# One-hot matrices through DMA and a VectorE comparison; key spreads and expert gating on ScalarE

## What was changed

The index goes to DRAM as 80 rows of 128; two DMAs for each half of the samples read each row back broadcast over 64 partitions, and one VectorE instruction per half compares it with the partition's number, in place. The 320 spreading matmuls, their weights and the Relu evictions go. One half's one-hots have one buffer for all tiles. ScalarE makes the block-diagonal keys of a1 and a2 in four pieces each, and gates the eight experts in eight; for the last three tiles VectorE sums them by halves. DEFER and LEAD have new values throughout, and so have some costs.

```diff
-    *[s for h in range(2) for u in range(5) for s in (
-        (f"g0_eq{5 * h + u}", PE, ["g0_idxTc"] + [f"g0_sam{n}" for n in range(4 * h)], f"M g0_eq{5 * h + u}"),
-        (f"g0_hot{5 * h + u}", ACTE, [f"g0_eq{5 * h + u}", "g0_table"]))],
+    ("g0_idxs", SP, ["g0_idxTc"]),
+    ("g0_wide0", SP, ["g0_idxs", "g0_table"]), ("g0_hot0", DVE, ["g0_wide0"]),
+    ("g0_wide1", SP, ["g0_idxs"]), ("g0_hot1", DVE, ["g0_wide1"]),
...
-    ("f1_y", PE, ["f1_p"], "S f1_y"), ("f1_mix", DVE, ["f1_y", "f1_gates"]),
+    ("f1_y", PE, ["f1_p"], "S f1_y"), ("f1_mix", ACTE, ["f1_y", "f1_gates"]),
...
-LEAD = 4050
+LEAD = 0
...
+    "g0_hot1": (800, 880), "g0_hot0": (800, 880),
+    "a1_kbd": (1180, 1290),
+    "a2_kbd": (1400, 1500),
+    "f1_mix": (1900, 2000),
+    "g0_wide0": (200, 5000), "g0_wide1": (200, 5000), "f1_total": (1500, 1590),
...
+                def store_index(t):
+                    sp.wait_ge(*done("g0_idxTc", t))
+                    sp.dma_start(idx_rows[t], idxT[t]).then_inc(idx_stored[t % G_SLOTS], 16)
+
+                def widen_index(c, t):
+
+                    sp.wait_ge(idx_stored[t % G_SLOTS], 16 * (t // G_SLOTS + 1))
+                    if c == 0:
+                        sp.wait_ge(table_filled[t % G_SLOTS], 64 * (t // G_SLOTS + 1))
+                    elif t:
+                        for n in range(4, HP):
+                            sp.wait_ge(*filled(f"g0_sam{n}", t - 1))
+                    for h, r in on_partition_halves():
+                        rows = idx_rows[t, 40 * h + 20 * c:40 * h + 20 * c + 20, :].rearrange("m q -> (m q)")
+                        sp.dma_start(onehot[t][c][r, :].bitcast(F16), rows.partition_broadcast(S)).then_inc(
+                            wide1_loaded if c else wide0_loaded[t % G_SLOTS], 16)
...
+                def keys_wide(t):
+
+                    act.wait_ge(*filled("a1_k", t))
+                    act.wait_ge(*done("w_half", 0))
+                    ps = slot("a1_k", t)
+                    for c in range(2):
+                        for h in range(2):
+                            ins = act.activation(kbd_wide[t][:, c, h, :], ps[:, c * P:(c + 1) * P], ACT.Copy, scale=half2[:, h:h + 1])
+                    ins.then_inc(did["a1_kbd"], 1)
+
+                def context_keys_by_head(t):
+
+                    act.wait_ge(*filled("a2_k", t))
+                    act.wait_ge(*done("w_bias", 0))
+                    act.wait_ge(*done("f0_add", t))
+                    ps = slot("a2_k", t)
+                    for h in range(4):
+                        ins = act.activation(kbd[t][:, h, :], ps[:, 0:P], ACT.Identity, scale=W["within4"][:, h:h + 1],
+                                             bias=a2_bkm[:, h:h + 1])
+                    ins.then_inc(did["a2_kbd"], 1)
...
+                def gate_experts(t):
+
+                    act.wait_ge(*done("f1_gates", t))
+                    act.wait_ge(*filled("f1_y", t))
+                    y = slot("f1_y", t).rearrange("p (e d) -> p e d", e=E)
+                    for e in range(E):
+                        ins = act.activation(gated[t][:, e, :], y[:, e, :], ACT.Copy, scale=gates[t][:, e:e + 1])
+                    ins.then_inc(did["f1_mix"], 1)
...
+                def total_experts(t):
+
+                    dve.wait_ge(*done("f1_mix", t))
+                    y = gated[t]
+                    link(dve.tensor_tensor(y[:, 0:4, :], y[:, 0:4, :], y[:, 4:8, :], ALU.add))
+                    link(dve.tensor_tensor(y[:, 0:2, :], y[:, 0:2, :], y[:, 2:4, :], ALU.add))
+                    link(dve.tensor_tensor(hbuf[t], x[t], y[:, 0, :], ALU.add))
+                    dve.tensor_tensor(hbuf[t], hbuf[t], y[:, 1, :], ALU.add).then_inc(did["f1_total"], 1)
...
+                def onehots(c, t):
+
+                    dve.wait_ge(*((wide1_loaded, 32 * (t + 1)) if c else (wide0_loaded[t % G_SLOTS], 32 * (t // G_SLOTS + 1))))
+                    dve.tensor_scalar(onehot[t][c], onehot[t][c].bitcast(F16), float(S // 2), W["query_pos"], ALU.add,
+                                      ALU.is_equal).then_inc(did[f"g0_hot{c}"], 1)
```

More of the change, by code:

```diff
@@ L71, in slices @@
     return [(pack, at, min(at + width, columns)) for at in range(0, columns, width)]
-LATE_LOADS = [("spread", 0, 20 * P)] + slices(3, 400) + slices(4, 400)
+LATE_LOADS = slices(3, 400) + slices(4, 400)
 LAST_LOAD = {pack: n for n, (pack, _, _) in enumerate(LATE_LOADS)}
@@ L94, in attention_steps @@
                   ("a1_q", PE, ["a1_xTc"], "M a1_q"), ("a1_qc", ACTE, ["a1_q"]),
-                  ("a1_k", PE, ["a1_xTc"], "M a1_k"), ("a1_kbd", DVE, ["a1_k"])]
+                  ("a1_k", PE, ["a1_xTc"], "M a1_k"), ("a1_kbd", ACTE, ["a1_k"])]
     else:
@@ L98, in attention_steps @@
                   ("a2_q", PE, ["a2_xTc"], "M a2_q"), ("a2_qm", ACTE, ["a2_q"]),
-                  ("a2_k", PE, ["c_xTc", "f0_add"], "M a2_k"), ("a2_kbd", DVE, ["a2_k"])]
+                  ("a2_k", PE, ["c_xTc", "f0_add"], "M a2_k"), ("a2_kbd", ACTE, ["a2_k"])]
     v_needs = {"a0": [], "a1": ["a1_xTc"], "a2": ["a0_norm", "c_xTc"]}[l]
@@ L135 @@
     ("g0_abs", ACTE, ["g0_index"]), ("g0_hat", ACTE, ["g0_abs"]),
-    *[s for h in range(2) for u in range(5) for s in (
-        (f"g0_eq{5 * h + u}", PE, ["g0_idxTc"] + [f"g0_sam{n}" for n in range(4 * h)], f"M g0_eq{5 * h + u}"),
-        (f"g0_hot{5 * h + u}", ACTE, [f"g0_eq{5 * h + u}", "g0_table"]))],
+    ("g0_idxs", SP, ["g0_idxTc"]),
+    ("g0_wide0", SP, ["g0_idxs", "g0_table"]), ("g0_hot0", DVE, ["g0_wide0"]),
+    ("g0_wide1", SP, ["g0_idxs"]), ("g0_hot1", DVE, ["g0_wide1"]),
     *[s for n in range(HP) for s in (
-        (f"g0_sam{n}", PE, [f"g0_hot{5 * (n // 4) + u}" for u in range(5)], f"M g0_sam{n}"),
+        (f"g0_sam{n}", PE, ["g0_hot0", "g0_hot1"][:n // 4 + 1], f"M g0_sam{n}"),
         (f"g0_samc{n}", ACTE, [f"g0_sam{n}"]))],
@@ L239, in all_steps @@
         steps[("a2_qm", t)][2].append(("w_bias", 0))
+        steps[("a2_kbd", t)][2].append(("w_bias", 0))
         steps[("a1_k", t)][2].append(("w_upc", 0))
@@ L258, in all_steps @@
         steps[("a2_k", t)][2].append(("w_load", LAST_LOAD[4]))
-        steps[("g0_eq0", t)][2].append(("w_load", 0))
+        if t:
+            steps[("g0_wide1", t)][2].extend((f"g0_sam{n}", t - 1) for n in range(4, HP))
     for t in range(SUMMED_BY_POOL, TILES):
-        engine, _, needs, takes = steps[("f1_mix", t)]
-        steps[("f1_mix", t)] = (engine, COST["f1_mix_all"], needs, takes)
         del steps[("f1_sum", t)]
+        put("f1_total", t, DVE, [("f1_mix", t)])
         steps[("f1_add", t)][2].remove(("f1_sum", t))
-        steps[("f1_add", t)][2].append(("f1_mix", t))
+        steps[("f1_add", t)][2].append(("f1_total", t))
     return steps
@@ L274 @@
            "w_bv": "w_bvc", "w_bo": "w_boc", "w_down": "w_downc", "w_up": "w_upc"}
-READ_BY.update({f"g0_eq{n}": f"g0_hot{n}" for n in range(10)} | {f"g0_sam{n}": f"g0_samc{n}" for n in range(HP)})
+READ_BY.update({f"g0_sam{n}": f"g0_samc{n}" for n in range(HP)})
 for _l in ("a0", "a1", "a2"):
@@ L283 @@
 COST = {
-    "p_xT": (879, 1061), "p_qk": (859, 1023), "p_sq": (863, 1037), "p_bias": (239, 399), "p_sk": (1725, 1966),
-    "r": (1929, 2076), "rt": (873, 1037), "a0_s": (1024, 1094), "w_lenT": (214, 283), "a0_v": (361, 452),
-    "w_qT": (202, 273), "a0_pT1": (437, 600), "a0_pT0": (437, 600), "w_cnT": (133, 223), "w_off": (572, 642),
[11 rows of a table removed]
-    "p_sqc": (598, 682), "w_len": (5255, 5340), "r_cb": (1203, 1288), "a0_vc": (610, 554), "w_cn": (1240, 1325),
[6 rows of a table removed]
-    "f1_add": (742, 828), "p_xTc": (476, 586), "p_own": (577, 687), "p_skc": (1033, 1143), "r_ca": (959, 1073),
[13 rows of a table removed]
-    "w_zero": (5304, 5337), "w_css": (515, 557), "w_table": (1439, 1474), "a0_qm": (571, 612), "a0_sub": (2286, 2326),
[5 rows of a table removed]
[L325 to L329, removed]
+    "p_xT": (1024, 1114), "p_qk": (859, 1021), "p_sq": (847, 1106), "p_bias": (303, 505), "p_sk": (1746, 1969),
+    "r": (1911, 2020), "rt": (923, 1037), "a0_s": (1015, 1094), "w_lenT": (213, 283), "a0_v": (281, 452),
+    "w_qT": (202, 272), "a0_pT1": (437, 601), "a0_pT0": (437, 600), "w_cnT": (152, 223), "w_off": (480, 570),
[9 rows of a table added]
+    "p_sqc": (598, 680), "w_len": (3811, 4926), "r_cb": (1203, 1288), "a0_vc": (582, 550), "w_cn": (1015, 1152),
[6 rows of a table added]
+    "f1_add": (738, 823), "p_xTc": (476, 586), "p_own": (578, 688), "p_skc": (1031, 1141), "r_ca": (964, 1074),
[11 rows of a table added]
+    "p_emb": (1227, 1204), "a0_xb": (850, 894), "w_zero": (5293, 5327), "w_css": (526, 561), "w_table": (1385, 1420),
[6 rows of a table added]
+    "w_downc": (148, 258), "w_up": (1037, 1127), "w_upc": (476, 586), "a0_lift": (1130, 1218), "a0_max": (1126, 1209),
+    "a2_lift": (1131, 1214), "a2_max": (1103, 1207), "a2_sub": (2283, 2325), "f1_y": (1723, 1885),
+    "f1_mix": (1900, 2000), "w_bx": (807, 883), "w_bv": (210, 281), "w_bvc": (156, 266), "w_bo": (325, 488),
```

(108 more changed lines are left out.)

20 lines of the change are left out of this document (4 added, 16 removed), and 122 rows, old and new, of tables (COST, DEFER).

## The program it belongs to

```python
# sampled attention (layer 0)
loc_x = jnp.mod(ref + off + loc, sign_lens[:, None, None, None])
ix = ((loc_x / (key_len - 1) * 2.0 - 1.0 + 1.0) * key_len - 1.0) / 2.0
x0 = jnp.floor(ix); dx = ix - x0
i0 = x0.astype(jnp.int32); i1 = i0 + 1
sk = 0.5 * ((1.0 - dx)[..., None] * _gather_pad0(Kh, i0) + dx[..., None] * _gather_pad0(Kh, i1))
sv = 0.5 * ((1.0 - dx)[..., None] * _gather_pad0(Vh, i0) + dx[..., None] * _gather_pad0(Vh, i1))
# mixture (layer 1)
y = jnp.einsum('bsd,edf->bsef', x, expert_W) + expert_b
out = jnp.einsum('bsef,bse->bsf', y, comb) / K
```

## Where the time went without the edit

| what | value |
|---|---|
| time before, median of 3 | 341.67 us (341.27 to 341.78) |
| the profiled execution | 342.87 us, span of its slowest core 340.6 us |
| TensorE busy | 293.5 us (86%) |
| its weight loads (they overlap) | 235.4 us |
| VectorE busy | 265.1 us (78%) |
| ScalarE busy | 239.4 us (70%) |
| GpSimd busy | 201.1 us (59%) |
| 150 to 180 us: TensorE, VectorE, ScalarE busy | 27.23, 25.18, 29.06 of 30 us |
| 300 to 320 us: TensorE, VectorE, ScalarE busy | 16.80, 18.58, 8.77 of 20 us |
| moved by DMA | 9.78 MB |

### Its profile

The page is one execution under the profiler, slowest core; times in us unless marked ns, Lnnn a source line. Parts: engine busy times, 40 slices in busy tenths (PEclk is TensorE's granted clock), DMA queues, the critical chain, the costliest instruction groups (busy, mean ns, idle before and its releaser), DMA issues.

```text
span 340.6 us, 13524 instructions; the slowest of 8 cores (335.2 to 340.6 us)
## 1 busy us (share of the span) xinstructions
PE 293.5 (86%) x5247; PEld 235.4 (69%) x5247; DVE 265.1 (78%) x783; ACT 239.4 (70%) x626; POOL 201.1 (59%) x423
## 2 busy tenths in 40 slices
PE   2999999997977898877997998998999998887681
PEld 1687667785867787776886886987779766654330
DVE  1466369796848494878699988789999999899994
ACT  2055678885788995989998798877998766554221
POOL 1940039986634819376757464778575476798532
PEclk9999999998599996989999999899999999997956
DMA  6500023331101010010101001000000000000000
GB/s 143 150 4 4 4 76 98 76 93 44 48 23 30 4 34 19 3 51 2 48 5 48 5 4 49 3 2 3 2 2 2 3 3 10 9 0 11 0 23 15
DMA packets 12694, 9.78 MB, mean 29 GB/s; under 512 B 1337, under 2 KB 12297, under 8 KB 12634
## 3 DMA queue, kind: packets, MB, share of 16 engines
q1 hardware_dynamic: 12634, 8.94, 10.0%
HBM read 5.29 MB, written 0.52 MB: 17 GB/s over the span
## 4 chain that ended last, share of the span: by engine, by line
PE 46%; DVE 29%; issue 10%; DMA 5%; ACT 5%; SPq 2%; POOL 2%; POOLq 0%; ACTq 0%; DVEq 0%
PE banks L1071 10%; PE banks L812 5%; PE banks L1056 5%; DVE rmax L1518 3%; PE banks L928 2%; DVE stat L1541 2%; SPq L723 2%; DMA pack<-in_pack 2%; PE banks L955 2%; PE banks L938 2%; ACT arena L1329 2%; PE banks L905 2%; PE banks L1132 2%; DVE hbuf L1551 2%; PE banks L1113 2%
## 5 line engine op out<-in xcount | busy, mean ns | idle before, releaser
L1329 ACT ACTIVATE arena<-banks 128x512 bf16<-128x512 f32 x80 | 45.0, 608 | 6.9 <-PE banks L1056 4.5
L1071 PE MATMUL banks<-arena 128*64 128x64 bf16 x1920 | 38.2, 199 | 5.9 <-issue 4.9
L1071 PEld LDWEIGHTS banks<-arena 128*64 128x64 bf16 x1920 | 35.2, 114 | 9.7 <-issue 8.1
L1872 POOL TENSOR_TENSOR slab<-slab,rmax 128x256 f32<-128x256 f32 x64 | 37.4, 614 | 7.0 <-DVE rmax L1518 7.0
L1860 POOL TENSOR_SCALAR rstd<-mv 128x1 f32<-128x1 f32 x56 | 12.4, 221 | 46.6 <-DVE mv L1542 44.6
L1861 POOL TENSOR_TENSOR rstd<-rstd,mhalf 128x1 f32<-128x1 f32 x56 | 31.6, 564 | 4.7
L1884 POOL TENSOR_TENSOR arena<-slab,hbuf 128x320 f32<-128x320 f32 x32 | 26.4, 858 | 11.9 <-ACT slab L1340 7.7
L1896 POOL TENSOR_TENSOR arena<-slab,mix 128x320 f32<-128x320 f32 x32 | 23.5, 774 | 16.2 <-DVE mix L1667 16.2
L1276 ACT ACTIVATE x<-hbuf,mv,rstd 128x128 f32<-128x128 f32 x48 | 23.7, 502 | 13.1 <-POOL mv L1865 12.8
L1340 ACT COPY slab<-banks 128x320 f32<-128x320 f32 x64 | 26.6, 434 | 7.8 <-PE banks L1071 6.8
L1056 PE MATMUL banks<-arena,spread 81*128 81x128 f16 x320 | 27.1, 232 | 2.7 <-ACT arena L1329 0.9
(11 more groups left out here) (247 smaller groups left out, 802.7 us busy)
## 6 DMA issues: line engine op xcount, KB each, us to landing
pack<-in_pack SPq DMA_DIRECT2D x10, 200.0 KB, 2.5
arena<-arena SPq DMA_DIRECT2D x16, 96.0 KB
arena<-arena SPq DMA_DIRECT2D x16, 94.5 KB
pack<-in_pack SPq DMA_DIRECT2D x1, 568.5 KB, 6.5
x<-in_x SPq DMA_DIRECT2D x2, 256.0 KB, 4.2
slab<-in_ctx SPq DMA_DIRECT2D x1, 512.0 KB, 7.5
out<-x SPq DMA_DIRECT2D x8, 64.0 KB, 1.5
pack<-in_pack SPq DMA_DIRECT2D x1, 464.5 KB, 5.4
```

The costliest lines, as they stand in the source:

```text
L1071: mm = pe.matmul(ps[b * S:(b + 1) * S, k * 64:(k + 1) * 64], onehot[t][:, n % 4 * NK + k, b * S:(b + 1) * S], rhs, start=(part == 0), stop ...
L1329: act.activation(onehot[t][:, at:at + 4, :].rearrange("p n q -> p (n q)"), ps, ACT.Relu).then_inc(did[f"g0_hot{u}"], 1)
L1872: ins = pool.tensor_tensor(by_head[:, at], by_head[:, at], spread(rmax[t][:, at], 2, S), ALU.subtract)
```

## Timing with the edit

The edit cost 1.4% of the run time.

| | before | after |
|---|---|---|
| median | 341.47 us (340.61 to 341.78) | 346.51 us (344.82 to 360.34) |
| ratio | | 1.0145 (1.0095 to 1.0195) |
| span of the profiled slowest core | 340.6 us | 343.0 us |
| TensorE, VectorE, ScalarE busy | 293.5, 265.1, 239.4 us | 275.3, 271.4, 235.2 us |
| moved by DMA | 9.78 MB | 19.98 MB |

The change made the kernel slower, by 1.45%, and the interval of the ratio leaves out 1. One execution of the changed kernel, 360.34 us, was disturbed (one die at a clock of 0.79), and the ratio leaves it out.

What follows compares the result with a forecast made beforehand. TensorE was taken to bind from 60 to 240 us, VectorE from 270 us. From 341.7 us, 10 us for the capped middle and 8 us for late VectorE relief gave 324 us, 8 in 10 between 313 and 337.

Steps and rivals of the forecast that it cites:

- TensorE binds between 60 and 240 us, and its 27 us come out of the middle, capped at 10: Middle, 60 to 240 us: 27.1 us of spreading matmuls leave TensorE; ScalarE and VectorE cap the gain at some 10 us.
- The trip adds 7 us per tile, mostly hidden by other tiles: One-hots' round trip through memory: store some 2 us, load about 7.5 us per half; 7 us more latency per tile, mostly hidden.
- VectorE takes the comparisons where it has room: Before the late stage: 16 comparisons of 2,560 columns on VectorE, 0.8 us each, 13 us in all, where it has room.
- the strongest way to the other side: Sampling stage onward: comparisons at float rate, 3.0 us each, 48 us in all, make VectorE the bound: about 352 us; slower 0.10.
- VectorE ends 8 us lighter: VectorE's whole load: loses near 25 us, gains 13 us of comparisons and 4.5 us of sums, ending about 8 us lighter.
- ScalarE ends 12 us lighter: ScalarE's whole load: loses 45.0 us of evictions, gains 16 small pieces per tile, 33 us in all; about 12 us lighter.
- The late relief of VectorE is worth 8 us, as TensorE is right behind: Late stage, from 270 us, where VectorE binds: its relief saves about 8 us, with TensorE right behind.

## Looking back

### Why the prediction was wrong

The forecast was 324 us, 17 to 18 us faster; the kernel came out at 346.5 us, 1.45% slower. The main cause is the new path of the one-hots: the index stored to memory, read back broadcast, and compared on VectorE. With the data and the waits of that trip taken away for tiles 3 to 7 the changed kernel took 336.3 us, and with their VectorE comparisons cut as well 334.1 us, 12.4 us less than with both: the path turns a gain of some 7 us into a loss of 5. The forecast's other 8 us, expected in the late stage, didn't come in any of these kernels, and why is open.

- **"TensorE binds between 60 and 240 us, and its 27 us come out of the middle, capped at 10."** This step failed: the 10 us came out as nothing. The work went: TensorE was busy 159.1 us in that stretch before and 137.1 after. The time didn't: the last sampled sum starts at 240.5 us in both traces. Without the trip of tiles 3 to 7 it starts at 231.7 us, and with their comparisons cut too at 230.3, so the new path took just about what TensorE's relief was to give. ScalarE, named as close behind, went from 150.3 to 124.4 us and wasn't the cap; VectorE rose from 142.5 to 151.9 us, and its comparisons were on the path. Even so TensorE worked only 18.9 of 30 us between 120 and 150 us with both taken away, against 24.9 before. What is still missing there isn't the trip of those tiles; the trips of the first three, the new order of steps and the lower granted clock (0.61 in that stretch, 0.89 before) were not told apart.
- **"The trip adds 7 us per tile, mostly hidden by other tiles."** This step failed too, since the sum put the trip at nothing. On the chain it took 10.8 us (135.0 to 145.8 us): a store of 1.8 us, 1.8 us to issue the broadcasts up to the last, and 7.1 us until that landed. Ahead of it on the same queue stood four table fills, 3.1 us, for which the index waited 2.7. And it wasn't hidden: taking it away for five tiles gave 10.3 us. It was the data of the broadcasts that counted: with the store and its wait left in and only the data cut the time fell by 5.7 us, though the comparisons had become 0.57 us longer each, and with store and wait gone as well it fell no further. The transfer was forecast at 7.5 us for a half; a broadcast of 320 KB, two to a half and partly at the same time, took 3.6 to 7.3 us from issue to landing, with a median of 5.1.
- **"VectorE takes the comparisons where it has room."** At 0.93 us each they were near the 0.8 us assumed, 14.9 us in all, so the strongest way to the other side (3.0 us each, 352 us) didn't happen; the time landed on that side by another road. But there was no room: VectorE has 26.8 of 30 us busy from 120 to 150 us, and with the comparisons of all tiles cut to a tenth of their columns the kernel took 341.8 us, 5.1 us less. The Trainium skill, VectorE: DVE Perf Modes, "What auto-detection actually checks", has such an operation at four elements a cycle; 2,560 columns in 0.93 us agree with that.
- **"VectorE ends 8 us lighter."** It ended 6.3 us heavier, 271.4 against 265.1 us. By the groups, 27.5 us went and 21.0 us came (forecast 25 and 17.5), near the forecast net; instructions that the change left alone grew by some 10 us, mostly those of the index and the samples: one step of the index went from 366 to 475 ns and the weighting of the samples from 325 to 459 ns on average. In the timeline from 127 to 144 us the slow ones lie beside GpSimd's products; how much of the loss of time is theirs wasn't isolated.
- **"ScalarE ends 12 us lighter."** The size was off: 4.2 us. The pieces took 38.4 us instead of 33 (those with a bias 0.38 us), which leaves 6.6 of the 45.0 us; the other instructions on ScalarE did not grow, but ScalarE's instructions overlap less (11.6 us instead of 15.4), and busy time counts an overlap once. The move itself is not the cause: with the pieces put back on VectorE in the changed kernel the time rose by 11 us, to 357.9. Nor does it stand alone: put into the kernel before, whose ScalarE had 29 of 30 us busy between 150 and 180 us, it cost 24 us.
- **"The late relief of VectorE is worth 8 us, as TensorE is right behind."** This step failed, and the clause contradicted the number. TensorE had 57.0 of the 60 us from 240 us on in the kernel before, and 56.95 after. VectorE fell from 56.4 to 49.9 us there, and the stretch from the start of the last sampled sum to the end grew, from 100.1 to 102.5 us. It is 102.4 us without the trip and 102.0 with the comparisons cut too, so the late stage is missing there as well: 334.1 us is 10 us more than the forecast. From 240 us to the end ScalarE is busy 79.5 us instead of 58.1 and GpSimd 69.3 instead of 60.8. Which of these loads, or the order, holds the late stage was not tried, so the cause of these 10 us stays open.
- **The order of steps**, replaced along with the rest, was not in the forecast. In another pair of orders, both searched anew, the changed kernel took 351.4 us and the one before 347.3 us, so the change is slower there too, by 1.4%; but those orders cost both kernels 5 to 6 us, so the order is worth as much as the change. Whether one exists in which the trip is hidden stays open.

### What to carry to other kernels

Before work is taken off the busiest engine of a pipelined stage, follow one tile through the new path and add up its time, with every DMA's issue time and what stands ahead of it in the queue. Here TensorE lost 22 us of work in the middle and the stage lost no time. A trip through memory that replaces on-chip work has to be covered by something named in the sum; a further slot or a place ahead of the table fills might do it, and neither was tried. And where two engines are both at 94 or 95% in a stage, as VectorE and TensorE were here, relieving one of them may be worth nothing.

### What the runs showed of the hardware

A VectorE instruction of 128x80 on the index took about 0.25 us or 0.8 us, and the long ones lay beside GpSimd's products. The timeline of the changed kernel (start, us), VectorE first, then GpSimd:

```profile
128.88 0.73 DVE L1615 TENSOR_SCALAR mix<-mix,lens 128x80 f32<-128x80 f32 x1
129.64 0.81 DVE L1616 SCALAR_TENSOR_TENSOR mix<-mix,lens 128x80 f32<-128x80 f32 x1
130.49 0.22 DVE L1617 TENSOR_SCALAR mix<-mix 128x80 f32<-128x80 f32 x1
```

```profile
127.07 3.29 POOL L1869 TENSOR_TENSOR arena<-slab,hbuf 128x320 f32<-128x320 f32 x4
130.44 0.22 POOL L1845 TENSOR_SCALAR rstd<-mv 128x1 f32<-128x1 f32 x1
```

While GpSimd's four products of 0.8 us ran, each VectorE step took as long as one of them; when they ended at 130.4 us, the steps fell back to a quarter of a microsecond. The Trainium skill, SBUF — State Buffer, "Who interferes with whom", has one of the two blocked for the other's whole instruction where both need their shared port, which agrees with these lengths.

The same comparison of 2,560 columns took 0.97 to 1.03 us from a source of 10 pieces and 1.54 us from one of 5. The Trainium skill, VectorE: DVE Perf Modes, "What auto-detection actually checks", wants the outermost dimension even, or equal in source and destination, for the fast mode with two ports. Written as five pieces each, the two would be equal, so the 1.54 us agree only if the destination's five pieces, which lie end to end, count as one row; no run isolates that.

The queue's own time counted: a table fill of 96 KB kept it 0.64 to 0.99 us, so four cost 3.1 us, against a median of 0.55 and 0.59 us for the two halves' broadcasts of 320 KB and 0.3 to 0.5 us for the index's store.
